# A block with ternary feed-forward weights: the second weight's total by way of memory, the constant term in the first total's product

**Trace summary.** The page is one execution under the profiler, slowest core; times in us unless marked ns, Lnnn a source line. Parts: engine busy times, 40 slices in busy tenths (PEclk is TensorE's granted clock), DMA queues, the critical chain, the costliest instruction groups (busy, mean ns, idle before and its releaser), DMA issues.

```text
span 103.0 us, 1610 instructions; the slowest of 8 cores (102.3 to 103.0 us)
## 1 busy us (share of the span) xinstructions
PE 96.3 (94%) x550; PEld 83.8 (81%) x550; DVE 78.9 (77%) x169; ACT 59.7 (58%) x100; POOL 33.9 (33%) x64
## 2 busy tenths in 40 slices
PE   5998999999999999999999999999999999999910
PEld 5787988788888888888887888788888988999900
DVE  1028693898999999997979986799879769676760
ACT  4035849899892998679600606347998376822000
POOL 0000000034322523453903826943391350413340
PEclk9999999999999999999999999999999999999996
DMA  2999999800000000000000000000000002001022
GB/s 29 258 190 343 303 296 363 280 8 0 0 3 0 0 0 3 6 0 0 0 0 0 0 6 0 3 0 0 0 0 0 0 6 102 0 3 68 34 102 102
DMA packets 2456, 6.46 MB, mean 63 GB/s; under 512 B 272, under 2 KB 784, under 8 KB 2192
## 3 DMA queue, kind: packets, MB, share of 16 engines
q1 hardware_dynamic: 2448, 6.36, 20.1%
HBM read 5.31 MB, written 1.05 MB: 62 GB/s over the span
## 4 chain that ended last, share of the span: by engine, by line
PE 72%; DVE 7%; DMA 6%; POOL 5%; issue 3%; ACT 1%; SPq 1%; POOLq 1%; DVEq 0%
PE psum L216 59%; PE psum L372 7%; DMA p_f<-in_x_t 6%; POOL rstd L847 4%; PE psum L371 3%; DVE x L708 1%; DVE stats L712 1%; DVE x1t_lo L735 1%; DVE x L698 1%; PE psum L368 1%; PE psum L394 1%; SPq L192 1%; POOL shift L851 1%; PE psum L288 1%; DVE g_lo L647 1%
## 5 line engine op out<-in xcount | busy, mean ns | idle before, releaser
L372 PE MATMUL psum<-v_hl,p_hi 128*128 128x512 f32 x56 | 20.0, 395 | 0.0
L371 PE MATMUL psum<-v_hl,p_lo 128*128 128x256 f32 x56 | 15.7, 280 | 0.0
L514 ACT ACTIVATE x<-x,shift,rstd 128x256 f32<-128x256 f32 x10 | 6.0, 599 | 16.6 <-POOL shift L851 16.6
L833 POOL TENSOR_TENSOR v_scaled<-v_f,p_rsum 128x256 f32<-128x256 f32 x8 | 6.9, 858 | 25.7 <-DVE p_rsum L685 25.4
L531 ACT ACTIVATE p_f<-psum,column 128x512 f32<-128x512 f32 x16 | 10.8, 688 | 4.2 <-PE psum L216 4.1
L216 PE MATMUL psum<-xt_hi,g_lo 128*128 128x512 f32 x32 | 12.8, 399 | 0.1
L216 PE MATMUL psum<-xt_lo,g_hi 128*128 128x512 f32 x32 | 12.5, 391 | 0.0
L216 PE MATMUL psum<-xt_hi,g_hi 128*128 128x512 f32 x32 | 12.5, 391 | 0.0
L847 POOL TENSOR_TENSOR rstd<-mean_var,neg_half 128x1 f32<-128x1 f32 x16 | 10.3, 641 | 6.1 <-DVE mean_var L716 6.0
L372 PEld LDWEIGHTS psum<-v_hl,p_hi 128*128 128x128 f32 x56 | 10.5, 188 | 2.1
L672 DVE TENSOR_REDUCE s_max<-psum 128x1 f32<-128x1024 f32 x8 | 9.7, 1216 | 2.1 <-PE psum L216 2.1
(11 more groups left out here) (99 smaller groups left out, 219.7 us busy)
## 6 DMA issues: line engine op xcount, KB each, us to landing
tern_raw<-in_w_t SPq DMA_DIRECT2D x2, 1024.0 KB, 11.8
x<-in_x SPq DMA_DIRECT2D x2, 512.0 KB, 14.0
out<-x SPq DMA_DIRECT2D x3, 256.0 KB, 2.4
wqk<-in_w_qk SPq DMA_DIRECT2D x2, 257.0 KB, 3.5
p_f<-in_x_t SPq DMA_DIRECT2D x2, 256.0 KB, 5.7
p_f<-in_x_t SPq DMA_DIRECT2D x1, 512.0 KB, 7.7
wv_raw<-in_w_v SPq DMA_DIRECT2D x1, 256.0 KB, 6.9
out<-x SPq DMA_DIRECT2D x2, 128.0 KB, 1.9
```

Source lines behind the costliest of these rows:

```text
L371: nc.tensor.matmul(*low, start=False, stop=False)
L372: last = nc.tensor.matmul(*high, start=False, stop=j == TILES - 1)
L833: nc.gpsimd.tensor_tensor(v_scaled[:], v_f[:, j, 0:D], p_rsum[:, j:j + 1].broadcast_to([P, D]), ALU.mult).then_inc(v_scaled_set, 1)
```

**Old kernel.**

| what | value |
| --- | --- |
| time, median of 3 runs | 105.84 us (104.98 to 108.54) |
| profiled execution: its own time / span of its slowest core | 104.84 us / 103.0 us |
| TensorE busy over the span | 96.3 us (94%) |
| VectorE, ScalarE, GpSimd busy over the span | 78.9, 59.7, 33.9 us |
| 17 to 47 us: TensorE, VectorE, ScalarE busy | 29.98, 27.97, 25.55 of 30 us |
| 60 to 90 us: TensorE, VectorE, ScalarE busy | 29.95, 24.36, 19.18 of 30 us |
| TensorE in the chain that ended last | 72% |
| DMA in the slices from 21 us to 82 us | at or near nothing |

**Computes.**

```python
# x: (8, 1024, 256) float32; W: (768, 256), W1: (1024, 256), W2: (256, 1024)
qkv = einsum('bsd,fd->bsf', x, W) + b;  q, k, v = split(qkv, 3)
attn = softmax(einsum('bik,bjk->bij', q, k) / 256, axis=1)   # over i, not over j
x = layernorm(x + einsum('bij,bjk->bik', attn, v))

def ternary(w):
    scale = maximum(mean(abs(w)), 1e-8)      # one number per weight
    return clip(round(w / scale), -1, 1)
h = gelu(einsum('bsd,fd->bsf', x, ternary(W1)) + b1, approximate=False)
out = layernorm(x + einsum('bsf,df->bsd', h, ternary(W2)) + b2)
```

**Change tried.** The product over the constant term's partial sums is dropped; the partial sums go into a second column of the first weight's product, which now also waits for them. VectorE takes the constant from that product and adds it to the first four tiles' terms, ahead of the first exponential's bias; the later tiles get it with the values' bias. The second weight's sums per partition are written to a tensor in memory, which each partition then reads whole, and VectorE sums its 128 numbers; this and the thresholds now stand behind the last tile's low part, directly ahead of the ternary values of the second weight. The product for that total and the wait of the third output tile on the scale are gone. The exponential's bias is a tensor_scalar with two column operands in place of a scalar_tensor_tensor.

```diff
--- before.py
+++ after.py
...
@@ -63,10 +63,13 @@
         tern = [w1[:].rearrange("p a b -> p (a b)"), w2[:].rearrange("p a b -> p (a b)")]
         PARTS = 4
         PART = D * FF // P // PARTS
-        abs_part, part_sum = sb("abs_part", [P, 2, PARTS]), sb("part_sum", [P, 2, 2])
-        dot_sum = sb("dot_sum", [P, 2])
+        abs_part = sb("abs_part", [P, 2, PARTS])
+
+        early_sums, late_sum = sb("early_sums", [P, 2]), sb("late_sum", [P, 1])
+        all_late = sb("all_late", [P, P])
+        total = sb("total", [P, 1])
         scale, cut = sb("scale", [P, 2]), sb("cut", [P, 2])
-        CONSTS = 8
+        CONSTS = 6
 
 
         xt_hi, xt_lo = sb("xt_hi", [P, DC, S], F32R), sb("xt_lo", [P, DC, S], F32R)
@@ -125,7 +128,6 @@
         ps_m = psum[:, 0:DC, 0:D + 2]
         ps_bias = psum[:, 2, 0:2 * DC].rearrange("p (c z) -> p c z", z=2)
         ps_g = [psum[:, bank, :] for bank in (4, 5, 7, 6)]
-        ps_dot = psum[:, 2, 2 * DC:2 * DC + 2]
         ps_v = [psum[:, bank, 0:DV] for bank in (6, 7, 3, 2, 6, 7, 6, 7)]
         ps_sums = psum[:, 6, 0:2]
         ACC = [7, 4, 6, 5, 7, 4, 6, 7, 4, 6, 7, 4, 6, 7, 4, 6]
...
@@ -202,6 +205,12 @@
                 sp.dma_start(x1[:, tiles, :], x_view[:, tiles, :]).then_inc(x_loaded[h], 16)
             sp.dma_start(column[:], cols).then_inc(cols_loaded, 16)
 
+
+            sp.wait_ge(abs_summed, 2)
+            sp.dma_start(sums, late_sum[:]).then_inc(late_out, 16)
+            sp.wait_ge(late_out, 16)
+            sp.dma_start(all_late[:], sums.rearrange("p z -> z p").broadcast_to([P, P])).then_inc(late_in, 16)
+
             stores = 0
             for tiles in STORES:
                 wait_normed(sp, TILES + tiles.stop)
@@ -242,8 +251,6 @@
                                                        for f in range(DC)])
                 last.then_inc(bias_psum, 1)
 
-                pe.wait_ge(bqk_set, 2)
-                products(ps_dot, [(ones[:], dot_sum[:])]).then_inc(dot_psum, 1)
 
             def values(j):
 
@@ -254,7 +261,6 @@
                     pe.wait_ge(wb_hi_set, 1)
                 elif j == 3:
                     pe.wait_ge(bias_set, 1)
-                    pe.wait_ge(dot_set, 1)
                 elif j == TPH:
 
                     pe.wait_ge(scale_set, W1 + 1)
@@ -335,12 +341,13 @@
                 for half in range(NH):
                     score_half(j, half)
 
-            def totals(n):
-
-                pe.wait_ge(abs_summed, n + 1)
-
-                pe.wait_ge(v_taken, [1, 7][n])
-                products(ps_sums, [(ones[:], part_sum[:, n, :])]).then_inc(abs_psum, 1)
+            def early_totals():
+
+
+                pe.wait_ge(abs_summed, 1)
+                pe.wait_ge(bqk_set, 2)
+                pe.wait_ge(v_taken, 1)
+                products(ps_sums, [(ones[:], early_sums[:])]).then_inc(abs_psum, 1)
 
             def mix_part(i, js):
 
@@ -350,9 +357,6 @@
                     if i == 0:
 
                         pe.wait_ge(v_taken, TILES)
-                    elif i == 2:
-
-                        pe.wait_ge(scale_set, W2 + 1)
                     elif i < 4:
 
                         pe.wait_ge(exp_done, TILES - SCORE_PAIRS + 1)
@@ -435,13 +439,13 @@
             for j in range(TPH):
                 values(j)
             scores(0)
-            score_half(1, 0); totals(W1); score_half(1, 1)
+            score_half(1, 0); early_totals(); score_half(1, 1)
             values(4); g_unit(2); scores(2)
             g_unit(3); values(5); scores(3)
             scores(4)
             values(6); scores(5)
             values(7); scores(6)
-            totals(W2); scores(7)
+            scores(7)
             first_mixes()
             for i in range(FIRST, 6):
                 mix(i)
@@ -602,15 +606,12 @@
                 nc.vector.memset(eps_tuple[:, :, 0:2], 0.0).then_inc(const_set, 1)
                 nc.vector.memset(eps_tuple[:, :, 2:3], D * LN_EPS).then_inc(const_set, 1)
                 nc.vector.memset(zero[:], 0.0).then_inc(const_set, 1)
-                nc.vector.memset(part_sum[:], 0.0).then_inc(const_set, 1)
-                nc.vector.memset(dot_sum[:], 0.0).then_inc(const_set, 1)
-                nc.vector.memset(v_bias[:, D + 1:DV], 0.0).then_inc(const_set, 1)
+                nc.vector.memset(v_bias[:, D:DV], 0.0).then_inc(const_set, 1)
                 for f in range(DC):
                     dve.wait_ge(wqk_loaded[f], 16)
                 nc.vector.tensor_tensor(bqk[:], bq_bk[:, :, 0], bq_bk[:, :, 1], ALU.mult).then_inc(bqk_set, 1)
-                dve.wait_ge(const_set, CONSTS)
                 dve.wait_ge(bqk_set, 1)
-                nc.vector.tensor_reduce(dot_sum[:, 0:1], bqk[:], AX_X, ALU.add).then_inc(bqk_set, 1)
+                nc.vector.tensor_reduce(early_sums[:, 1:2], bqk[:], AX_X, ALU.add).then_inc(bqk_set, 1)
                 dve.wait_ge(m_psum, 1)
                 nc.vector.tensor_scalar(wv_hi[:, :, D:DV], ps_m[:, :, D:D + 2], SCALE, None, ALU.mult).then_inc(wb_hi_set, 1)
                 dve.wait_ge(wb_hi_set, 1)
@@ -623,11 +624,8 @@
                                                    ALU.mult, ALU.subtract).then_inc(m_lo_set, 1)
                 xt_low(0)
                 xt_low(1)
-
                 dve.wait_ge(bias_psum, 1)
-                dve.wait_ge(dot_psum, 1)
                 nc.vector.tensor_scalar(g_bias[:], ps_bias[:, :, 1], SCALE, None, ALU.mult).then_inc(bias_set, 1)
-                nc.vector.tensor_scalar(v_bias[:, D:D + 1], ps_dot[:, 0:1], SCALE, None, ALU.mult).then_inc(dot_set, 1)
                 dve.wait_ge(wv_hi_set, 1)
                 nc.vector.tensor_tensor(wv_lo[:, :, 0:D], wv_raw[:], wv_hi[:, :, 0:D].bitcast(F32),
                                         ALU.subtract).then_inc(wv_lo_set, 1)
@@ -636,6 +634,7 @@
                 if j == 0:
                     dve.wait_ge(bv_loaded, 16)
                     dve.wait_ge(const_set, CONSTS)
+                if j == TPH:
                     dve.wait_ge(dot_set, 1)
                 dve.wait_ge(v_psum, j + 1)
                 nc.vector.tensor_tensor(v_f[:, j, :], ps_v[j], v_bias[:], ALU.add).then_inc(v_taken, 1)
@@ -647,14 +646,36 @@
                 nc.vector.scalar_tensor_tensor(g_lo[:, c, columns], ps_g[u], g_bias[:, c:c + 1],
                                                g_hi[:, c, columns].bitcast(F32), ALU.add, ALU.subtract).then_inc(g_lo_set, 1)
 
-            def abs_sums(n):
-                dve.wait_ge(abs_set, PARTS * (n + 1))
-                nc.vector.tensor_reduce(part_sum[:, n, 0:1], abs_part[:, n, :], AX_X, ALU.add).then_inc(abs_summed, 1)
+            def early_sum():
+                dve.wait_ge(abs_set, PARTS)
+                nc.vector.tensor_reduce(early_sums[:, 0:1], abs_part[:, W1, :], AX_X, ALU.add).then_inc(abs_summed, 1)
+
+            def late_sums():
+                dve.wait_ge(abs_set, 2 * PARTS)
+                nc.vector.tensor_reduce(late_sum[:], abs_part[:, W2, :], AX_X, ALU.add).then_inc(abs_summed, 1)
+
+            def late_totals():
+                dve.wait_ge(late_in, 16)
+                nc.vector.tensor_reduce(total[:], all_late[:], AX_X, ALU.add).then_inc(late_total, 1)
+
+            def constant_term():
+
+
+                dve.wait_ge(abs_psum, 1)
+                dve.wait_ge(v_taken, TPH)
+                nc.vector.tensor_scalar(v_bias[:, D:D + 1], ps_sums[:, 1:2], SCALE, None, ALU.mult).then_inc(dot_set, 1)
+                dve.wait_ge(dot_set, 1)
+                nc.vector.tensor_scalar(v_f[:, 0:TPH, D:D + 1], v_f[:, 0:TPH, D:D + 1], v_bias[:, D:D + 1], None,
+                                        ALU.add).then_inc(terms_set, 1)
 
             def thresholds(n):
 
-                dve.wait_ge(abs_psum, n + 1)
-                nc.vector.tensor_scalar(scale[:, n:n + 1], ps_sums[:, 0:1], 1.0 / (D * FF), MIN_SCALE,
+                if n == W1:
+                    dve.wait_ge(abs_psum, 1)
+                else:
+                    dve.wait_ge(late_total, 1)
+                total_n = [ps_sums[:, 0:1], total[:]][n]
+                nc.vector.tensor_scalar(scale[:, n:n + 1], total_n, 1.0 / (D * FF), MIN_SCALE,
                                         ALU.mult, ALU.max).then_inc(scale_set, 1)
                 dve.wait_ge(scale_set, n + 1)
                 nc.vector.tensor_scalar(cut[:, n:n + 1], scale[:, n:n + 1], 0.5, None, ALU.mult).then_inc(cut_set, 1)
@@ -675,10 +696,12 @@
             def exp_bias(j):
 
                 t = v_f[:, j, D:D + 1]
-                dve.wait_ge(v_taken, j + 1)
+                if j < TPH:
+                    dve.wait_ge(terms_set, 1)
+                else:
+                    dve.wait_ge(v_taken, j + 1)
                 dve.wait_ge(max_set, j + 1)
-                nc.vector.scalar_tensor_tensor(s_bias[:, j:j + 1], s_max[:, j:j + 1], t, t,
-                                               ALU.subtract, ALU.add).then_inc(bias_ready, 1)
```

(18 more changed lines are left out.)

**After the run.** The kernel now needs 12.3% more time.

The changed kernel took 118.0 us (median, 117.59 to 118.92) against 105.54 us for the kernel before, a ratio of 1.123 (95% interval 1.119 to 1.127). It is slower by 12.5 us. The medians leave the runs as they came; the ratio is of undisturbed runs alone.

What follows compares the result with a forecast made beforehand. The prediction took TensorE, with what makes it wait, to set the time; a 0.22 us saving and residuals 0.4 us late summed to +0.2 us, no measurable change, and it forecast 105.9 us, range 104.8 to 107.0.

Steps and rivals of the forecast that it cites:

- The round trip through memory starts near 39 us and should have landed long before: Second weight's sums stored and reloaded ahead of its ternary values: start near 39 us, landed long before needed, no delay counted.
- The strongest way to the slower side: All 0.8 us stays on VectorE, scores wait for their late operand, memory round trip late: 108.2 us; slower by over 2%: 0.05.
- TensorE bounds the kernel, and the chain from the residuals has no slack: TensorE busy 29.98 of 30 us from 17 to 47; residuals lead without slack to its feed-forward product at 65.12 us.
- 0.22 us less: TensorE's saving from removing the second total's product, near 40 us: 0.32 + 0.13 - 0.23.
- The first exponential's bias 0.8 us later: On VectorE, the bias waits for the first total's product and two small operations, moving from 18.88 to about 19.7 us.
- Most of that stays: VectorE, almost without idle time from 25 to 47 us, keeps most of the bias's 0.8 us delay.
- the +0.4 us of the sum: Residuals on VectorE about 0.4 us late, passed on to TensorE's first feed-forward product at 65.12 us.
- the thresholds taken out -0.3: VectorE between 25 and 47 us: removing the thresholds there takes about 0.3 us off the delay.
- the new operations +0.65: VectorE ahead of the second weight's ternary values: a sum over 128 elements and two small operations, some 0.65 us.
- idle time -0.60 and perhaps -0.5: VectorE's idle time: 0.60 us ahead of the first residual and perhaps 0.5 us near 48 us.
- -0.22 + 0.4: The forecast's sum, TensorE's saved product plus late residuals: +0.2 us, no measurable change; within 2%: 0.92.
- The cheaper bias gives little back, as the next operation waits for GpSimd instead: The exponentials' cheaper bias operation gives little back, as the next one then waits for GpSimd; no size given.

**Why the prediction was wrong.**

**The main cause, outright.** The change stores the second weight's 128 sums per partition as 128 neighbouring pieces of 4 bytes. That store took 15.9 us on the slowest core, and with the load behind it 20.5 us, where the time available was some 10 us. VectorE, which works in order, stood idle for 10.6 us ahead of the total, TensorE then for 9.6 us ahead of its fifth output tile, and after that pause it ran 5 us at half clock, worth 2.3 us. (This core had also begun its scores some 2.4 us late; the others waited 10.3 to 11.9 us.) With the total summed by a product again and the rest of the change kept the kernel took 105.0 us; with the memory part alone added to the kernel before, 117.9 us.

**"The round trip through memory starts near 39 us and should have landed long before": this is the step that failed.** The start was right, 38.9 to 39.5 us on seven cores. For the landing neither a row nor a price was given; the nearest in the list of transfers before are the output's stores, 128 and 256 KB in 1.9 and 2.4 us, which say nothing of small neighbouring pieces. In the event 512 bytes in pieces of 4 took up to 16.4 us, and store and load together 20.5 to 22.9. With the same pieces 64 or 512 bytes apart the store took 1.9 to 2.3 us, and one piece of 512 bytes at most 1.2 us. So "long before" would have held for a store whose pieces lie apart; for this one the term of the sum was set at nothing where VectorE waited 10.6 us.

The Trainium skill's page "DMA: Bandwidth & Descriptors", section "Anatomy of one DMA — SWDGE (gpsimd) path", puts the fixed cost of a transfer near 2.0 us, lays most of it on the confirmation that the last byte has landed in the target memory, and says of that wait that it "can cause a surprisingly long delay especially when the write target is HBM". The spread stores agree (1.9 to 2.3 us here, though issued by SyncE), the one piece of 512 bytes took less, 1.1 to 1.2; the slow store agrees in that the wait is at its end, with a DMA share of 0.00 from 46 to 57.5 us while it is outstanding. The same page of the Trainium skill, section "Specifications", says that below 512 bytes a transfer becomes a read-modify-write; no run here shows whether it does. That by itself doesn't explain the 16 us, since the pieces 64 bytes apart are as small and land in 2.

**"The strongest way to the slower side": named, but at 108.2 us.** It took together a late round trip, a bias that stays 0.8 us late, and scores that wait for it, and put all three at 2.3 us above the forecast, with no working shown. The round trip had no bound from a row, because no row of the kernel before has a store of 4-byte pieces. And what a late total does was not followed on: here TensorE's wait cost its whole length, as nothing behind it had slack, and the clock on top. The Trainium skill's page "TensorE: Matmul & The Clock Gate", section "Part 1: The HAM clock gate (the "warmup" mystery)", has the array fall back to 1.2 GHz after an idle time; the trace agrees, with a granted clock of 0.50 from 66 to 71 us after 9.6 us of standing still.

**TensorE bounds the kernel, and the chain from the residuals has no slack: right.** The delay of the residuals came through whole, with the slow stretch on top. The first residual moved from 53.3 to 65.0 us, by 11.7, the first product of the feed-forward part from 65.1 to 78.75 us, by 13.6, and the slowest core's span from 103.0 to 116.3, by 13.3.

**"0.22 us less" for the product of the second weight's total, which went: right in the trace**, too small to see in the time. With this product back in place of the transfers and the rest of the change kept, the kernel was no slower than the kernel before (0.994 of it), so nothing shows that the removal was worth anything.

**The first exponential's bias 0.8 us later: about right in size, wrong in its effect.** With the product put back in place of the transfers, it moved by 0.9 us against the maximum before it. "Most of that stays" was wrong: by 47 us VectorE was level with the kernel before, and ahead of the residuals it had 1.1 us of idle time, not less than 0.6. With the round trip quick (one piece of 512 bytes), and with the new operations behind the last low part, 0.7 us of idle time was still there and the kernel took 104.9 us. So the +0.4 us of the sum was nothing as well. Nor did it follow from its own terms: the first bias +0.8, the thresholds taken out -0.3, the new operations +0.65, idle time -0.60 and perhaps -0.5 make 0.05 us, or 0.55 without the last. And -0.22 + 0.4 on the 105.84 us measured before makes 106.0 us, where 105.9 was forecast.

**The cheaper bias gives little back, as the next operation waits for GpSimd instead: right in what it gives.** The bias took 0.27 us in every tile, where it had taken 0.67 in five of eight, and the low part behind it took 1.33 to 1.54 us in those tiles where it had taken 1.21; from the reciprocal to the end of the low part it is 1.9 us where it was 2.0. That GpSimd is what is waited for fits the times but was not tested: in the last of these tiles GpSimd's scaling of the values ran from 45.38 to 45.99 us before, and the bias ended at 46.01; in the changed kernel it ran from 47.54 to 48.15, across the start of the low part at 47.69.

**What to carry to other kernels.**

Don't price a small transfer by a large one: ask how its pieces lie in memory. A column of 128 numbers, stored from 128 partitions to neighbouring addresses, took 8 to 17 us here, with 64 bytes between them 2 (a load that gathers them again was not tried); the product that sums them over the partitions on the spot costs TensorE 0.22 us. And put nothing that waits for a transfer ahead of work that TensorE needs on an engine that works in order; if TensorE stands still for many microseconds, add the slow stretch behind it to the bill.

**What the runs showed of the hardware that was not expected.**

- The price of a store depends on how close its pieces of 4 bytes lie: 128 neighbouring ones took 8.4 to 16.4 us in the changed kernel, 32 neighbouring ones 3.4 to 11.4, and 128 at 64 bytes or 512 bytes 1.9 to 2.3.
- Where such a store was confirmed early, the load of the same place behind it was slow instead. Core 7 of the changed kernel had its store landed after 8.4 us and its load after another 14.0, while core 6 had 15.9 and 4.6:

```profile
all_late<-sums SPq DMA_DIRECT2D x1, 64.0 KB, 14.0
sums<-late_sum SPq DMA_DIRECT2D x1, 0.5 KB, 8.4
```

  The sum is 20.5 to 22.9 us on all eight, and with 32 pieces 16.1 to 17.0. That the writes are still being worked off in memory after the confirmation, or that the load meets those of other cores, would both look like this.
- What stays open: all eight cores store at about the same moment, and whether they hinder one another or each only itself was not tried. Core 6 issued its store, counted from its own start, at least 2.2 us later than the others and had the shortest sum, 20.5 us against 21.3 to 22.9; that may point to something the cores share, but one run doesn't show it. Whether the wait would have been hidden with the total behind the first residuals, in place of ahead of them, was not tried either. It is not known what makes most of the price with 32 pieces already, and what lies between 4 and 64 bytes of spacing.
